# A zero fill on GpSimd that waits for the block spans, and one more group of one-hots ahead of the transposes

**Profile.** How to read it: one execution, slowest core, us unless ns; L and a number is a source line. 1 busy time by engine, 2 the same in 40 slices (tenths; PEclk the granted TensorE clock), 3 DMA queues, 4 the chain that set the end, 5 groups by cost and what they waited for, 6 DMA issues and landing times. The chain is left out here.

```text
span 1295.0 us, 18219 instructions
## 1 busy us (share of the span) xinstructions
PE 1094.1 (84%) x5797; PEld 864.5 (67%) x5798; DVE 619.4 (48%) x1376; ACT 462.6 (36%) x866; POOL 134.6 (10%) x149
## 2 busy tenths in 40 slices
PE   1888964799989899880699999979999999995699
PEld 1334734688978788770577888867878878783474
DVE  8776646556656475554632222322433434247325
ACT  3975412355436354530223333331121212112543
POOL 3000001222232222226000000000000000001000
PEclk9899986899999899995799999989999999997999
DMA  3000073756668685734301424641322303003031
GB/s 110 1 2 1 1 268 112 269 185 241 239 231 330 231 315 209 254 118 138 131 1 65 163 96 164 227 139 66 98 105 65 138 32 105 1 1 134 7 133 58
DMA packets 79379, 167.81 MB, mean 130 GB/s; under 512 B 5808, under 2 KB 22624, under 8 KB 78816
## 3 DMA queue, kind: packets, MB, share of 16 engines
q1 hardware_dynamic: 72368, 149.58, 32.5%
q0 software_dynamic: 3360, 11.01, 2.7%
q10 hardware_dynamic: 3600, 6.56, 1.3%
HBM read 137.50 MB, written 29.62 MB: 129 GB/s over the span
## 5 line engine op out<-in xcount | busy, mean ns | idle before, releaser
L970 PE MATMUL ps_h<-rowsT,w_sb 128*128 128x128 f32 x1536 | 184.4, 283 | 15.8 <-DMA w_sb<-in_L_ffn_w 14.8
L970 PEld LDWEIGHTS ps_h<-rowsT,w_sb 128*128 128x128 f32 x1536 | 183.4, 200 | 19.6 <-issue 17.9
L102 PE MATMUL ps_y<-w_hl,hT_hl 128*128 128x512 f32 x576 | 142.2, 403 | 15.9 <-DVE hT_hl L1052 15.7
L102 PEld LDWEIGHTS ps_y<-w_hl,hT_hl 128*128 128x128 f32 x576 | 107.5, 190 | 44.5 <-DVE hT_hl L1052 20.2
L1117 PE MATMUL ps_a<-hw,countT 128*128 128x512 f32 x512 | 123.0, 392 | 6.2 <-DVE hw L1602 6.2
L1117 PEld LDWEIGHTS ps_a<-hw,countT 128*128 128x128 f32 x512 | 95.8, 188 | 28.5 <-issue 6.0
L102 PE MATMUL ps<-meanT,w_hl 128*128 128x512 f32 x384 | 94.3, 395 | 4.6 <-DVE w_hl L1426 4.6
L102 PE MATMUL ps<-xnT,w_hl 128*128 128x512 f32 x384 | 92.3, 389 | 0.0
L1575 ACT ACTIVATE z<-z,gate 128x512 f32<-128x512 f32 x32 | 23.2, 725 | 190.5 <-DVE z L1611 190.5
L102 PEld LDWEIGHTS ps<-meanT,w_hl 128*128 128x128 f32 x384 | 73.4, 192 | 20.4 <-DVE w_hl L1426 5.0
L1013 ACT ACTIVATE hT<-ps_h,b1T 128x128 f32<-128x128 f32 x192 | 54.7, 368 | 88.4 <-PE ps_h L970 88.3
(11 more groups left out here) (310 smaller groups left out, 1633.2 us busy)
## 6 DMA issues: line engine op xcount, KB each, us to landing
w_sb<-in_L_ffn_w SPq DMA_DIRECT2D x32, 2048.0 KB, 9.2
hT_dram<-h_hl SPq DMA_DIRECT2D x16, 1024.0 KB, 4.0
w<-in_L_gnn_Wl SPq DMA_DIRECT2D x8, 1024.0 KB, 6.7
w<-in_L_gnn_Wr SPq DMA_DIRECT2D x8, 1024.0 KB, 9.1
hT_first<-hT_dram SPq DMA_DIRECT2D x16, 512.0 KB, 4.4
hT_last<-hT_dram SPq DMA_DIRECT2D x16, 512.0 KB, 4.3
f_sb<-in_L_ffn_f SPq DMA_DIRECT2D x2, 4096.0 KB, 14.0
y_dram<-y_out ACTq DMA_DIRECT2D x25, 256.0 KB, 5.0
```

The lines of the kernel that those rows point to most:

```text
L102: ins = pe.matmul(ps, left(a, i), right(b, i), start=start and u == 0, stop=stop and u == len(terms) - 1, **kw)
L970: ins = pe.matmul(ps_h[:, f, :], w1_sb[:, b, c, f * P:(f + 1) * P], rowsT[:, c, :], start=c == 0, stop=c == DC - 1)
```

**Timings so far.**

| | before |
|---|---|
| median of 3 runs | 1299.45 us (1297.45 to 1300.29) |
| profiled execution: its time, its span | 1296.62 us, 1295.0 us |
| mean granted TensorE clock | 0.942 |
| busy: PE, DVE, ACT, POOL | 84%, 48%, 36%, 10% |
| busy in 20 to 30 us: PE, DVE, ACT | 0.46, 9.38, 6.31 us |
| busy in 50 to 60 us: PE, DVE, ACT | 8.79, 8.83, 9.91 us |
| one group of low one-hots on ScalarE | 8 passes of Abs 2.43 us, one Relu 1.06 us, a group each 3.43 us |
| first and last counting window on DVE (start, end) | 41.19 us, 117.85 us |

**Reference program.**

```python
def _L0_gnn_ref(x, edge_index, weight, bias):
    n = x.shape[0]
    adj = jnp.zeros((n, n), dtype=x.dtype)
    adj = adj.at[edge_index[0], edge_index[1]].set(1.0)
    adj = adj.at[edge_index[1], edge_index[0]].set(1.0)
    adj = adj + jnp.eye(n, dtype=x.dtype)
    deg = jnp.sum(adj, axis=1)
    dinv = 1.0 / jnp.sqrt(deg)
    adj = adj * dinv[:, None] * dinv[None, :]
    return adj @ (x @ weight) + bias
...
x = x + _L0_gnn_ref(_layernorm(x, axis=-1), edge_index, L0_gnn_weight, L0_gnn_bias)
```

**Modification.** GpSimd waits for `lohi_ready`, which VectorE raises with the last operation on the block spans, before it fills `exact` with zeros. ScalarE makes four groups of low one-hots ahead of the turned tiles, where it made three, and thirteen behind them.

```diff
                 pool.memset(hot_lo[:, EC:ECP, :], 0.0).then_inc(consts, 1)
+                pool.wait_ge(lohi_ready, 1)
                 pool.memset(exact[:, :, :], 0.0).then_inc(consts, 1)
...
                 act.wait_ge(rows_ready, 2)
-                for k in range(3):
+                for k in range(4):
                     low_hots(k)
                 for t in range(TT):
                     take_tile(act, ps_t, st, t, xnT_ready, xnT_turned)
-                for k in range(3, EC // LB):
+                for k in range(4, EC // LB):
                     low_hots(k)
```

**Estimate beforehand.** VectorE's serial chain was taken to bound the first 40 us. Moving it up about 6.8 us, less one or two, left 5 to 7, taken as 6: from 1299.5 us to 1293.4 us, range 1290.0 to 1298.0.

**Effect.** The kernel needs nearly the same time, 0.39% less.

| | before | after |
|---|---|---|
| median, 13 runs each | 1300.28 us (1297.07 to 1302.19) | 1296.01 us (1290.58 to 1299.09) |
| ratio, 95% interval | | 0.9961 (0.995 to 0.9973) |
| profiled execution: its time, its span | 1296.62 us, 1295.0 us | 1296.31 us, 1294.7 us |
| its mean granted TensorE clock | 0.942 | 0.935 |

The kernel is faster: 4.3 us by the medians, about 5.1 us by the ratio (0.0039 x 1300). What the change did is read at milestones near the start.

What follows compares the result with a forecast made beforehand.

Steps and rivals of the forecast that it cites:

- VectorE's first cast: Head of VectorE's chain, making the row of numbers, 128x512: its 8.21 us put down to GpSimd's zero fill, not its cost.
- the fourth group of one-hots: ScalarE, before the first turned tile: costs 3.43 us within a 4.30 us wait, worth nothing itself and harms nothing.
- the edge lists: Loads in the first four microseconds: about 142 KB moved, covering the edges' 136 KB, so they don't take back the gain.
- The 5.2: Predicted end, in us, of VectorE's first cast once the big zero fill is moved; it ended at 11.99 before.
- a short fill that ends at 4.8: Fill of the one-hots' end, over by about 4.8 us: the only fill that can still hold the cast.
- a pass of 0.60 us: VectorE's cost for a pass of the cast's width, taken from the statistics as 4.83 / 8.
- the batch-norm statistics of x: VectorE, 13.9 to 18.7 us, beside the moved fill that runs to about 20.9: expected undisturbed.
- small operations behind them: VectorE operations behind the statistics: expected held by the moved fill for one or two microseconds at most.
- 5 to 7 us: Gain expected to be left after the hold on the small operations; taken as 6 us.
- 6.8 us less one or two: Chain down to the block spans moves up about 6.8 us; small operations are held one or two microseconds.
- later stages keep the gain: Stages after the head of the kernel follow in order and were expected to keep the gain, taken as 6 us.

**Why the prediction was right in its mechanism and a little high in its size.**

The main cause of the gain: GpSimd's 6.9 us zero fill no longer holds VectorE's first cast, which took 8.21 us and now takes 1.35. The chain behind it on VectorE gets to the block spans (each block's lowest and highest value) 6.87 us earlier, and the time fell by 4.3 us by the medians and 5.1 by the ratio. With the delayed fill alone the ratio to before is 0.9953 (0.9937 to 0.997), with the fourth group of one-hots alone 0.9997 (0.9983 to 1.001).

- **That the first cast is held back by the fill, and isn't expensive by itself: right.** With the fill doubled in the kernel before, the cast behind the first one, 136 numbers wide, was held as well: 7.02 us where it takes 0.21. The load of x, which in the kernel before lands at about 11.9 us, as the cast ends, isn't what held it: with the fill moved it still took 9.3 us from issue to landing, and the cast ended at 5.13. The Trainium skill, SBUF — State Buffer, section "SBUF: two separate sides", says of the port pair that VectorE and GpSimd share that it is "an exclusive lock, not a bandwidth split": the loser waits for the whole instruction. The trace agrees: in the kernel before the cast ended 0.28 us behind the fill, and the one behind it in the doubled fill 0.08 us behind the second.
- **That the cast would end at 5.2 us and the spans be there at about 13.9, with the edge lists in time: right** (5.13 and 13.81, no wait for the edges). The 5.2 was in part luck: the forecast's own terms, a short fill that ends at 4.8 and a pass of 0.60 us, give 5.4. The pass, priced by the statistics, was put too high: 0.29 us went by between the short fill's end and the cast's.
- **That the batch-norm statistics of x run undisturbed beside the moved fill, and small operations behind them are held for one or two microseconds: right.** The statistics took 4.82 us beside the fill, and the copy of the variances (eight numbers per partition) 1.54 us in place of 0.17. With the fill cut in two so that its first part ended before that copy, the copy took 0.17 us again. The Trainium skill's section "Who interferes with whom" on the same page (SBUF — State Buffer) lists copies and casts among the operations that can take the shared pair in VectorE's 2-port modes, and says that an operation with at most one SBUF input outside those modes doesn't contend. The copy, held for 1.37 us, agrees with the first; the statistics ran at full speed, as the second would have it of an operation outside those modes.
- **That the fourth group of one-hots is worth nothing and does no harm: right in the time, as far as it could be measured.** It fits into ScalarE's wait for the first turned tile (0.87 us left of 4.30 with the fill as before). Without it the delayed fill did as well or better (1294.98 us against 1296.01), within the intervals. The reason given, that VectorE paces the counting windows, holds only in part: from 41 to 117 us of the kernel before VectorE's one-hots waited 21.2 us for TensorE's counting, while that counting waited 5.9 us for VectorE's one-hots and only 0.4 us for ScalarE's.
- **That 5 to 7 us are left, taken as 6: a little high, if not clear of the noise.** Measured are 4.3 us by the medians and 5.1 by the ratio (3.5 to 6.5 by its interval). In the trace 5.50 us of the shift were left where VectorE begins to write the normalized x, since the copy's hold took 1.37 of 6.87. The forecast's own terms, 6.8 us less one or two, give 4.8 to 5.8; the 6 lay above them.
- **That later stages keep the gain: true only to about a microsecond.** In the traced execution 4.22 us were left at VectorE's first operation behind the counting windows. Of the 5.50 us, 0.44 went where TensorE turned the tiles (7.08 us against 6.62). About one more went as TensorE's clock was granted at half (1.2 of 2.4 GHz) earlier with respect to the work. It fell after the turned tiles and the wait behind them, and caught the first five counting matmuls (2.31 us); in before it fell behind them (1.33 us). The moved fill by itself doesn't bring this: with the delayed fill alone the five matmuls took 1.30 us, with the fourth group alone 2.31. Over all six kernels they took 1.30 to 1.35 us in the three with three groups ahead of the tiles, and 2.31, 2.31 and 1.50 in the three with four. So the fourth group may cost up to a microsecond here; one trace of each can't tell it from chance, and this stays open.

How much of a shift at the head passes to the end is known only roughly: doubling the fill shifted the first normalized x by 6.75 us and the time by 5.8 us by the ratio (3.8 to 7.8), from a little over half of the shift to all of it.

**What to carry to other kernels.**

Look for a VectorE copy or cast that takes many times what its width asks, and for a GpSimd instruction that ends just ahead of it. Then place the GpSimd work beside operations that the traces show undisturbed, here the batch-norm statistics, and look at which copy comes next: 0.17 us of copy was held for 1.37 more. With that copy freed, by a fill cut in two, the chain behind it came 1.35 us earlier; that the time gains as much isn't shown, as the intervals of the two kernels overlap.

**What was not expected of the hardware.**

- The held cast wasn't let in between two GpSimd instructions that followed at once: in the kernel before it began to wait during the short fill (3.69 to 4.84), and the big fill, from 4.80, went ahead of it. Where GpSimd did the big fill twice and waited for its own first fill in between, the cast got its turn there, ending at 12.00, and the second fill took 7.09 us in place of 6.91.
- The hold doesn't go by the width of what is held: with the fill doubled a cast of 136 numbers took 7.02 us, and with the fill moved a copy of eight took 1.54, each till just behind the fill's end (0.08 and 0.03 us).
- The phase of TensorE's clock against the work moves single milestones by a microsecond: the same five counting matmuls took 1.30 to 2.31 us in the traces of six kernels. A change of 4 us is thus not read from the ends of two profiled executions (0.3 us apart here), but from milestones and from medians.
